# Flamingo block on one core: probabilities moved by ScalarE copies, x laid down in permuted column order

## The chip, the cores and the metric

One core of a Trainium2 chip runs the whole kernel. The metric is the device time of one execution in microseconds; less is better.

## The reference, cut to what matters

Eight batches of 100 query rows attend to 722 context rows of 2048 features (queries are the layer-normalised x, keys and values are the same context), then comes a linear layer with 6-bit packed weights:

```
def xattn(query, key):
    a = jnp.einsum('bqd,bkd->bqk', query, key)
    e = jax.nn.softmax(a, axis=-1)
    return jnp.einsum('bqk,bkd->bqd', e, key)
x = x + jnp.tanh(g_xattn[0]) * xattn(_layernorm(x), ctx_4096)          # x (8, 100, 2048), ctx (8, 722, 2048)
x = x + jnp.tanh(g_ffn[0]) * ffn(_layernorm(x), qweight, scale, zero, bias)   # 2048 -> 2048
```

All in f32.

## The kernel before

**Layout.** The context of a batch lies in `raw` as four pieces of 512 columns: piece g on partitions 32g to 32g+31, keys in 23 blocks of 32 along the free axis (six tiles of four blocks, `load_ctx`). Two batches fit.

**Scores.** VectorE turns 32x32 squares of `raw` into `rT` (`keys_turned`, L941), 16 steps of 768 elements a batch, in a ring of 5; TensorE multiplies each step with the turned queries `qT` (`scores`, L1090). A feature chunk c takes column 16j+c of each piece, so a square reads every sixteenth column, and `queries` (L1073) reads x in the same stride.

**Softmax and values.** `row_max` and `exps` give the probabilities `E`. `probs` turns them on TensorE in 23 overlapping pieces of 128 keys, one for each start of 32 keys, in five fills of a PSUM bank. ScalarE writes the high part to `ph`, VectorE the remainder (`probs_lo`). A value unit is two blocks: ScalarE makes `vhi` (L592), and `vlo` = raw - `vhi` comes from GpSimd (L534) or, for the units in `ON_VECTOR` (three of twelve, five in the last batch), from VectorE (L838). Five unit slots. `attend` (L1116) walks the 23 blocks and sums into four PSUM banks, one for each piece g, which needs the probabilities of a block on the partitions of every piece.

**Order.** Everything is written out by hand: in loop i TensorE does `scores(i + 1)`, with the turns of `E` for batch i between its steps, then `attend(i)`, with the queries of batch i+2 between its blocks. VectorE does `residual(i - 1)`, the rest of the transposes of batch i+1 with `probs_lo` and the statistics of the next x hooked in after given steps, `row_max`, the second norm's statistics, its `vlo` units, and five transposes ahead. ScalarE has `exps`, `vhi`, both norms and the copies out of PSUM in one written order.

**Loads.** SP issues all loads in one order: x of batch b (`next_x`, L351, into `xa`, after the queries of batch b-1 are turned), the finished rows `x1_out` (L360) and `rows_out` (L365, after `ln2_norm`), then the context tiles of batch b, each after the tile that it overwrites was used (`used` waits for its `vlo` units). x of batch 2 is issued by ScalarE (L685), ahead of `exps(0)`.

**End.** After `scores(LAST)` come `attend(LAST - 1)`, then `attend(LAST)` directly, with the first turns of the norm's rows (`normed`) and of the weights between blocks, then the linear layer. Those turns use the same two PSUM banks in a fixed order (`fill`): each waits until the copies before it, `rows_lo` on VectorE among them, have emptied the bank.

Of the kernel before, what the change touches and what calls it, by code (L numbers as in the profile page):

```python
# [19 lines left out]
def flamingo_block(nc, x, ctx_in, g_xattn, g_ffn, qweight, wscale, wzero, wbias, out):  # L20
# [30 lines left out]
    ON_VECTOR = [{7, 9, 11}] * LAST + [{1, 3, 5, 9, 11}]  # L51
# [11 lines left out]
    PARTS = [[NBLK - 3, NBLK - 2, NBLK - 1, 0, 1]] + [list(range(f, min(f + 5, NBLK - 3))) for f in range(2, NBLK - 3, 5)]  # L63
    PF = len(PARTS)
    P_ORDER = [list(range(PF))] * LAST + [[1, 2, 3, 0, 4]]
    assert PF == 5

# [11 lines left out]
    with ExitStack() as stack:  # L79
# [24 lines left out]
        E = sb("E", [P, 32 * NBLK + 96])  # L104
        ph = sb("ph", [P, 2, NBLK, R], F32R)
# [97 lines left out]
        s_vlo = [sem("s_vlo_pool"), sem("s_vlo_dve")]  # L203
# [41 lines left out]
        fill("P", LAST, 2, 1)  # L245
        fill("x", 0, 2)
        fill("P", LAST, 1, 3)
        fill("P", LAST, 1)
        fill("W", 0, 2)
        fill("P", LAST, 1, 4)  # L250
# [33 lines left out]
        def runs(parts):  # L284

            cuts = [i for i in range(len(parts)) if i == 0 or parts[i] != parts[i - 1] + 1] + [len(parts)]
            return [(parts[a], z - a) for a, z in zip(cuts, cuts[1:])]

# [16 lines left out]
        LO = {}  # L305
        for b in range(B):
            for u in range(UNITS):
                by = int(u in ON_VECTOR[b])
                LO[b, u] = by, 1 + sum(v[0] == by for v in LO.values())

        def lo_made(eng, b, u):

            by, count = LO[b, u]
            eng.wait_ge(s_vlo[by], count)
# [15 lines left out]
        def _(sp):  # L330
# [11 lines left out]
            def used(b, t):  # L342

                for u in (2 * t, 2 * t + 1):
                    lo_made(sp, b, u)
# [144 lines left out]
        def _(pool):  # L490
# [39 lines left out]
            def context_lo(b, u):  # L530
# [3 lines left out]
                pool.tensor_tensor(vlo[:, k, 0:n], keys, vhi[:, k, 0:n].bitcast(F32), ALU.subtract).then_inc(s_vlo[0], 1)  # L534

            def contexts_lo(b, units):
                for u in units:
                    if u not in ON_VECTOR[b]:
                        context_lo(b, u)
# [29 lines left out]
        def _(act):  # L569
# [39 lines left out]
            def exps(b):  # L609
# [6 lines left out]
                act.activation(E[0:R, 32 * NBLK:], scores[:, 0:96], ACT.Exp, **how)  # L616
                act.activation(E[0:R, 0:K], scores, ACT.Exp, accum_out=soft[0:R, b % 2, 1:2], **how).then_inc(s_exp, 1)

            def probs(b, f):
# [3 lines left out]
                at = 0  # L623
                for first, n in runs(PARTS[f]):
                    last = act.activation(ph[:, 0, first:first + n, :], T[k][:, at * R:(at + n) * R].rearrange("p (s r) -> p s r", r=R), ACT.Copy)  # L625
                    at += n
                last.then_inc(s_phi, 1)
# [57 lines left out]
            act.dma_start(xa[0:R, 0:D], x[2]).then_inc(s_xa, 16)  # L685
# [4 lines left out]
            for i in range(LAST):  # L690
                for f in range(PF):
                    probs(i, f)
                    if i >= 2 and f == 2:
                        ln2_norm(i - 2)
# [9 lines left out]
                else:  # L704
                    contexts_hi(i, range(6, 10))
                    probs(LAST, 1)
                    contexts_hi(i, range(10, UNITS))
                    probs(LAST, 2)
# [5 lines left out]
                    contexts_hi(LAST, range(1, 3))  # L714
                    probs(LAST, 3)
                    contexts_hi(LAST, range(3, SLOTS))
                    probs(LAST, 0)
            weights(0)
            probs(LAST, 4)
# [40 lines left out]
        def _(dve):  # L760
# [11 lines left out]
            def ln1_stats(b, c):  # L772
# [3 lines left out]
                elif c == 0:  # L776
                    dve.wait_ge(s_xa, 16 * b)
# [45 lines left out]
            def probs_lo(b, f):  # L823

                k, u = bank("P", b, f)
                dve.wait_ge(s_phi, PF * b + P_ORDER[b].index(f) + 1)
                at = 0
                for first, n in runs(PARTS[f]):
                    last = dve.tensor_tensor(ph[:, 1, first:first + n, :], T[k][:, at * R:(at + n) * R].rearrange("p (s r) -> p s r", r=R),  # L829
                                             ph[:, 0, first:first + n, :].bitcast(F32), ALU.subtract)  # L830
                    at += n
                last.then_inc(s_free[k], 1)

            def context_lo(b, u):

                k, n, keys = unit_at(b, u)
                dve.wait_ge(s_vhi, b * UNITS + u + 1)
                dve.tensor_tensor(vlo[:, k, 0:n], keys, vhi[:, k, 0:n].bitcast(F32), ALU.subtract).then_inc(s_vlo[1], 1)  # L838
# [16 lines left out]
            def unpack_piece(n, k):  # L855
# [3 lines left out]
                if k == 0:  # L859
                    dve.wait_ge(s_w[n % 2], 16 * (n // 2) + 16)  # L860
                    if n == 0:
                        for t in (2, 3):
                            lo_made(dve, LAST - 1, t)
# [66 lines left out]
            def keys_turned(b, steps, between={}):  # L930
                for s in steps:
# [8 lines left out]
                    keys = raw[:, b % 2, first // (4 * HALF), at:at + blocks * W].rearrange("p (k j c) -> p c k j", j=32, c=CH)  # L940
# [6 lines left out]
            dve.memset(E[:, K:32 * NBLK], 0.0).then_inc(s_epad, 1)  # L947
# [17 lines left out]
            for i in range(LAST):  # L965
                if i >= 1:
                    residual(i - 1)
                hooks = {6 + 2 * f: lambda f=f: probs_lo(i, f) for f in range(PF)}
# [6 lines left out]
                if i == 0:  # L975
                    hooks[5] = first_coef
# [9 lines left out]
            context_lo(LAST - 1, 7)  # L986
            context_lo(LAST - 1, 9)
# [273 lines left out]
```

## Time and profile before

| | us |
|---|---|
| runs shown | 650.53 and 664.50, median 657.52 |
| profiled execution | 652.0 |
| its span | 650.2 |
| TensorE / VectorE / ScalarE / GpSimd busy | 562.9 / 481.5 / 216.0 / 220.9 |

The span runs from the first to the last instruction of the profiled execution; 1.8 us of its time lie outside. Start-up and batch 0 fill the first 93 us, six more rounds of scores and attention follow up to 387 us, the last two attentions to 453 us, the linear layer the rest.

### The profile page before, as it was taken

Reading aid. Unit: us, or ns where it says so; the run is one execution under the profiler, and the core shown is the slowest. Engines: PE = TensorE matmul, PEld = TensorE weight load, DVE = VectorE, ACT = ScalarE, POOL = GpSimd, SP = SyncE. Lnnn points to the kernel's source line nnn. Section 1 sums busy time; section 2 is a strip of 40 time slices with the busy share of each in tenths; the row PEclk is TensorE's granted clock in tenths of the full one; section 3 lists DMA queues with packets and bytes.
Section 4 is the critical chain, followed back from the end, with each engine's and each line's share of the span. In section 5 each row is a group of like instructions: output and inputs, shape, how many; then the busy total and the mean of one; then the engine's idle time right before and its main releaser. Section 6 shows DMA issues by size and latency. Waiting matters only on the chain.

```text
span 650.2 us, 10397 instructions
## 1 busy us (share of the span) xinstructions
PE 562.9 (87%) x4270; PEld 335.6 (52%) x4270; DVE 481.5 (74%) x576; ACT 216.0 (33%) x278; POOL 220.9 (34%) x219
## 2 busy tenths in 40 slices
PE   5738699889889789789799586597999999999997
PEld 5614357457466356366456354465556444444445
DVE  5549577989979879879979588749585946753544
ACT  2201128137245245245255224475432222120000
POOL 2008019429449349349359209344100000000000
PEclk7868879999999999999999879789999999999999
DMA  8999718819479669679679732649683799993321
GB/s 200 218 246 227 170 52 191 238 41 217 144 181 196 203 169 198 198 183 209 202 170 207 197 102 98 243 147 287 238 266 101 173 191 151 266 197 92 85 70 38
DMA packets 58378, 113.82 MB, mean 175 GB/s; under 512 B 21966, under 2 KB 22222, under 8 KB 54046
## 3 DMA queue, kind: packets, MB, share of 16 engines
q1 hardware_dynamic: 41580, 108.13, 63.6%
q10 hardware_dynamic: 16750, 5.01, 6.9%
q8 instruction: 34, 0.56, 0.4%
q14 instruction: 14, 0.11, 0.1%
HBM read 89.26 MB, written 19.66 MB: 168 GB/s over the span
## 4 chain that ended last, share of the span: by engine, by line
PE 36%; DVE 32%; DMA 16%; ACT 6%; issue 5%; SPq 3%; POOL 0%; DVEq 0%; ACTq 0%
PE S L1176 16%; DVE rT L941 14%; DMA xa<-in_x 9%; DVE vlo L838 9%; PE pv L1176 8%; DMA raw<-in_ctx 4%; PE S L1090 4%; PE T L1059 3%; ACT vhi L592 3%; DMA raw<-in_L_ffn_qweight 2%; PE pv L1116 2%; SPq L335 2%; DVE stats L762 2%; DVE ph L829 2%; DVE xres L814 1%
## 5 line engine op out<-in xcount | busy, mean ns | idle before, releaser
L1090 PE MATMUL S<-rT,qT 128*100 128x338 f32 (+3 forms) x544 | 186.0, 486 | 57.8 <-DVE rT L941 54.5
L941 DVE STREAM_TRANSPOSE rT<-raw 128x768 f32<-128x768 f32 x129 | 184.6, 1461 | 26.2 <-DMA raw<-in_ctx 26.2
L534 POOL TENSOR_TENSOR vlo<-raw,vhi 128x1024 fp32r<-128x1024 f32 x70 | 178.2, 2575 | 32.5 <-ACT vhi L592 32.5
L1090 PEld LDWEIGHTS S<-rT,qT 128*100 128x100 f32 x544 | 87.6, 178 | 137.6 <-DVE rT L941 86.4
L1116 PE MATMUL pv<-vhi,ph 32*100 32x512 f32 (+1 forms) x736 | 125.0, 398 | 2.6 <-POOL vlo L534 2.6
L1116 PE MATMUL S<-vhi,ph 32*100 32x512 f32 (+1 forms) x736 | 126.2, 398 | 0.0
L592 ACT ACTIVATE vhi<-raw 128x1024 fp32r<-128x1024 f32 x96 | 94.8, 1020 | 17.4 <-PE S L1116 13.2
L838 DVE TENSOR_TENSOR vlo<-raw,vhi 128x1024 fp32r<-128x1024 f32 (+1 forms) x26 | 72.6, 2829 | 28.5 <-ACT vhi L592 28.5
L1176 PE MATMUL S<-raw 128*128 128x512 f16 x320 | 73.2, 385 | 3.3 <-issue 3.3
L1116 PE MATMUL S<-vlo,ph 32*100 32x512 f32 (+1 forms) x368 | 75.0, 390 | 0.0
L1116 PEld LDWEIGHTS pv<-vhi,ph 32*100 32x100 f32 (+1 forms) x736 | 63.5, 161 | 21.4 <-issue 4.6
L514 POOL TENSOR_SCALAR ln<-mr 100x1 f32<-100x1 f32 x16 | 5.6, 348 | 202.2 <-DVE mr L770 201.7
L1116 PE MATMUL pv<-vlo,ph 32*100 32x512 f32 (+1 forms) x368 | 74.2, 391 | 0.0
L625 ACT ACTIVATE ph<-T 128x500 fp32r<-128x500 f32 (+2 forms) x48 | 22.6, 488 | 143.9 <-PE T L1059 143.9
L1116 PEld LDWEIGHTS S<-vhi,ph 32*100 32x100 f32 (+1 forms) x736 | 64.8, 161 | 4.0
L1176 PEld LDWEIGHTS S<-raw 128*128 128x128 f16 x320 | 31.4, 99 | 40.7 <-ACT raw L574 3.5
L1176 PE MATMUL pv<-raw 128*128 128x512 f16 x192 | 42.6, 379 | 0.6 <-DVE late L919 0.6
L1059 PE MATMUL T<-ident,xa 100*128 100x100 f32 (+2 forms) x176 | 26.8, 301 | 11.5 <-DVE ph L829 6.0
L919 DVE TENSOR_TENSOR late<-S,consts 128x512 f32<-128x512 f32 (+2 forms) x19 | 12.8, 673 | 31.5 <-PE S L1176 31.5
L1116 PEld LDWEIGHTS pv<-vlo,ph 32*100 32x100 f32 (+1 forms) x368 | 32.0, 162 | 4.7
L1116 PEld LDWEIGHTS S<-vlo,ph 32*100 32x100 f32 (+1 forms) x368 | 32.5, 162 | 2.1
L656 ACT ACTIVATE xa<-raw 128x2048 f16<-128x2048 f16 x8 | 15.3, 1910 | 54.7 <-DVE raw L876 48.5
(108 smaller groups left out, 597.3 us busy)
## 6 DMA issues: line engine op xcount, KB each, us to landing
raw<-in_ctx SPq DMA_DIRECT2D x160, 256.0 KB, 7.6
raw<-in_L_ffn_qweight SPq DMA_DIRECT2D x16, 768.0 KB, 9.5
rows_scratch<-xres SPq DMA_DIRECT2D x8, 800.4 KB
xres<-in_x SPq DMA_DIRECT2D x8, 800.0 KB
x_scratch<-xres SPq DMA_DIRECT2D x8, 800.0 KB
late<-x_scratch SPq DMA_DIRECT2D x24, 256.0 KB, 7.3
out_y<-late SPq DMA_DIRECT2D x23, 256.0 KB, 4.0
xa<-in_x SPq DMA_DIRECT2D x6, 800.0 KB
```

The costliest lines, as they stand in the source:

```text
L335: sp.dma_start(tile_at(b, t)[32 * g:32 * g + 32, 0:whole * W].rearrange("i (k e) -> i k e", k=whole), ctx_in[b, first:last, g * W:(g + 1) ...
L534: pool.tensor_tensor(vlo[:, k, 0:n], keys, vhi[:, k, 0:n].bitcast(F32), ALU.subtract).then_inc(s_vlo[0], 1)
L592: act.activation(vhi[:, k, 0:n], keys, ACT.Copy).then_inc(s_vhi, 1)
L625: last = act.activation(ph[:, 0, first:first + n, :], T[k][:, at * R:(at + n) * R].rearrange("p (s r) -> p s r", r=R), ACT.Copy)
L656: act.activation(wn[n % 2], unp[n % 2].rearrange("p j g -> p (j g)").bitcast(F16), ACT.Copy, bias=-float(BIAS16)).then_inc(s_wn, 1)
L762: dve.bn_stats(stats[0:R, k, c, :], src[0:R, c * 512:(c + 1) * 512]).then_inc(s_stat[k], 1)
L838: dve.tensor_tensor(vlo[:, k, 0:n], keys, vhi[:, k, 0:n].bitcast(F32), ALU.subtract).then_inc(s_vlo[1], 1)
L941: dve.transpose(rT[:, step % RING, 0:n * blocks * 32], keys[:, c:c + n]).then_inc(s_keys, 1)
L1059: last = pe.transpose(dst(T[k]), src, ident[0:n, 0:n])
L1090: last = pe.matmul(into[0:R, g, begin:begin + width], qT[:, c + e, :], rT[:, step % RING, e * blocks * 32:e * blocks * 32 + width], start= ...
L1116: last = pe.matmul(pv[g][0:R, :], ph[32 * g:32 * g + r, p, (block - g) % NBLK, :], v[32 * g:32 * g + r, k, h * W:(h + 1) * W], start=(bloc ...
L1176: last = pe.matmul(ACC[(j + k) % NA][0:r, cols], xT[m][:, h, c, :], WT[nb % 2][:, c, cols], start=(c == 0 and h == 0), stop=(c == CH - 1 a ...
```

## The change

1. **Probabilities.** `E` is turned in six pieces of 128 keys without overlap, in two fills of three. The high part and the remainder go to copy 0 of `ph`; then ten ScalarE copies (`MOVES`, each 32 or 64 partitions x 1200 elements) write the three copies shifted by 32, 64 and 96 partitions. For the last batch VectorE makes them, ten of 600 elements after each fill. `attend` waits for them at block 0 (in the last batch also at block 12). The small second `Exp` is gone.
2. **Values.** `ON_VECTOR` is gone: GpSimd makes every `vlo`.
3. **x.** From batch 1 on, x is loaded with its columns permuted, four DMAs of 100 rows x 16 runs of 32 columns for each batch, where it was one DMA of whole rows. Chunk c is then 32 neighbouring columns of each piece, so the transposes of batches 1 to 7 read runs of 32 and the queries read 128 neighbouring columns.
4. **Order.** The turns of `E` move to steps 1 and 2 of `scores`, `probs_lo` to steps 5 and 6, `ln2_norm` behind the copies; the end is rewritten to match.

```
-    PARTS = [[NBLK - 3, NBLK - 2, NBLK - 1, 0, 1]] + [list(range(f, min(f + 5, NBLK - 3))) for f in range(2, NBLK - 3, 5)]
+    PF = 2
+    PT = NT // PF
-        E = sb("E", [P, 32 * NBLK + 96])
-        ph = sb("ph", [P, 2, NBLK, R], F32R)
+        E = sb("E", [P, NT * P])
+        ph = sb("ph", [P, Q, 2, NT, R], F32R)
+        def load_x(eng, b):
+            for g in range(Q):
+                eng.dma_start(xa[0:R, 0:D].rearrange("r (c g j) -> r g c j", g=Q, j=32)[:, g],
+                              x[b].rearrange("r (g c j) -> r g c j", g=Q, j=32)[:, g]).then_inc(s_xa, 16)
+        MOVES = [(c, dst, n, (dst + 32 * c) % P) for c in range(1, Q) for n in (64 if c == 2 else 32,) for dst in range(0, P, n)]
-                sp.dma_start(xa[0:R, 0:D], x[b]).then_inc(s_xa, 16)
+                load_x(sp, b)
-                act.activation(E[0:R, 32 * NBLK:], scores[:, 0:96], ACT.Exp, **how)
+            def copy_probs(b):
+                for f in range(PF):
+                    k, u = bank("P", b, f)
+                    act.wait_ge(s_free[k], u + 1)
+                for c, dst, n, src in MOVES:
+                    act.activation(ph[dst:dst + n, c], ph[src:src + n, 0].bitcast(F32), ACT.Copy).then_inc(s_copied, 1)
-            act.dma_start(xa[0:R, 0:D], x[2]).then_inc(s_xa, 16)
+            load_x(act, 2)
             exps(0)
...
                 for f in range(PF):
                     probs(i, f)
-                    if i >= 2 and f == 2:
-                        ln2_norm(i - 2)
+                copy_probs(i)
+                if i >= 2:
+                    ln2_norm(i - 2)
                 exps(i + 1)
...
+            def copy_last_probs(f):
+                k, u = bank("P", LAST, f)
+                dve.wait_ge(s_free[k], u + 1)
+                tiles = slice(PT * f, PT * (f + 1))
+                for c, dst, n, src in MOVES:
+                    dve.tensor_copy(ph[dst:dst + n, c, :, tiles, :], ph[src:src + n, 0, :, tiles, :].bitcast(F32)).then_inc(s_copied_last, 1)
...
+                    keys = raw[:, b % 2, first // (4 * HALF), at:at + blocks * W]
+                    keys = keys.rearrange("p (k c j) -> p c k j" if b else "p (k j c) -> p c k j", j=32, c=CH)
...
-                hooks = {6 + 2 * f: lambda f=f: probs_lo(i, f) for f in range(PF)}
+                hooks = {5 + f: lambda f=f: probs_lo(i, f) for f in range(PF)}
...
-                    for u in sorted(ON_VECTOR[i]):
-                        context_lo(i, u)
                     keys_turned(i + 2, range(RING))
+            unpack(1)
+            probs_lo(LAST, 0)
+            rows_lo(0, 0)
+            copy_last_probs(0)
+            residual(LAST - 1)
             probs_lo(LAST, 1)
...
+            copy_last_probs(1)
+            ln2_stats(LAST - 1)
             rows_lo(0, 1)
-            ln2_stats(LAST - 1)
             rows_lo(1, 0)
...
+                    if block % (4 * PT) == 0:
+                        written("P", b, block // (4 * PT))
+                        if b == LAST:
+                            pe.wait_ge(s_copied_last, len(MOVES) * (block // (4 * PT) + 1))
+                        elif block == 0:
+                            pe.wait_ge(s_copied, len(MOVES) * (b + 1))
...
-                scores(i + 1, {5 + 2 * f: lambda f=f: probs(i, f) for f in range(PF)})
+                scores(i + 1, {1 + f: lambda f=f: probs(i, f) for f in range(PF)})
```

## Rows read from the trace of the kernel before

**Rows 1.** Windows, one per round: length, engine busy (count), clock, DMA share, GB/s.

```profile
93.30:140.20 46.90, 42.61 (x383) 26.71 (x383) 40.30 (x38) 19.43 (x26) 25.58 (x18) 1.00 0.65 162
140.20:186.80 46.60, 42.71 (x383) 27.68 (x387) 42.68 (x43) 21.43 (x28) 27.52 (x26) 1.00 0.66 167
186.80:235.20 48.40, 42.76 (x383) 27.51 (x383) 42.84 (x42) 21.42 (x28) 27.37 (x26) 1.00 0.81 193
235.20:283.90 48.70, 42.76 (x383) 26.07 (x387) 42.76 (x43) 21.44 (x28) 27.47 (x26) 1.00 0.78 188
283.90:331.40 47.50, 42.71 (x383) 27.55 (x387) 42.85 (x43) 21.43 (x28) 27.44 (x26) 1.00 0.80 200
```

**Rows 2.** Chain that ended last, 186 to 236 us: start, length, what.

```profile
193.81 5.34 DVE vlo L838 x2
...
199.67 2.91 DVE vlo L838
...
205.85 16.25 DMA xa<-in_x
...
222.13 0.69 DVE stats L762
...
233.81 1.40 PE S L1090 x4
```

**Rows 3.** Timelines of GpSimd, TensorE and SP in that round: start, length, engine, line.

```profile
189.98 2.41 POOL L534 TENSOR_TENSOR vlo<-raw,vhi 128x1024 fp32r<-128x1024 f32 x1 [1.17 <-ACT vhi L592]
...
205.39 6.70 PE L1090 MATMUL S<-rT,qT 128*100 128x384 f32 x20
...
224.50 0.28 SPq L365 DMA_DIRECT2D rows_scratch<-xres  x1
```

**Rows 4.** Windows of the DMA queue's stretches, columns as in Rows 1.

```profile
116.60:120.60 4.00, 2.42 (x12) 1.27 (x10) 4.00 (x6) 0.65 (x2) 4.00 (x2) 1.00 0.65 219
193.80:216.00 22.20, 21.04 (x208) 13.93 (x201) 22.20 (x17) 11.14 (x15) 21.54 (x16) 1.00 0.98 202
216.40:221.00 4.60, 3.18 (x14) 1.67 (x13) 3.16 (x4) 0.59 (x1) 0.21 (x1) 1.00 0.66 197
```

**Rows 5.** The page's DMA queues: packets, MB, share of 16 engines' span.

```profile
q1 hardware_dynamic: 41580, 108.13, 63.6%
q10 hardware_dynamic: 16750, 5.01, 6.9%
```

**Rows 6.** Groups by form, 236 to 284 us: busy, mean ns.

```profile
L941 DVE STREAM_TRANSPOSE rT<-raw 128x768 f32<-128x768 f32 x16 | 23.3, 1477 | 2.0 <-DMA raw<-in_ctx 2.0
L592 ACT ACTIVATE vhi<-raw 128x1024 fp32r<-128x1024 f32 x11 | 11.2, 1055 | 1.4 <-PE S L1116 1.3
L762 DVE BATCH_NORM_STATS2 stats<-xa 100x6 f32<-100x512 f32 x4 | 2.7, 675 | 0.0
L814 DVE SCALAR_TENSOR_TENSOR xres<-S,soft,xres 100x512 f32<-100x512 f32 x2 | 1.4, 739 | 0.0
L793 DVE TENSOR_REDUCE soft<-S 100x1 f32<-100x722 f32 x2 | 1.8, 910 | 1.2 <-PE S L1090 1.2
```

**Rows 7.** Chain that ended last, the start-up.

```profile
18.33 0.43 SPq L335
...
20.76 2.98 SPq L335
...
27.64 13.77 DMA raw<-in_ctx
...
60.56 19.34 DMA xa<-in_x
```

**Rows 8.** Timelines of GpSimd and VectorE in `attend(LAST - 1)`.

```profile
392.11 1.23 DVE L838 TENSOR_TENSOR vlo<-raw,vhi 128x1024 fp32r<-128x1024 f32 x1 [1.58 <-ACT vhi L592]
393.94 9.39 POOL L534 TENSOR_TENSOR vlo<-raw,vhi 128x1024 fp32r<-128x1024 f32 x4
394.88 9.53 DVE L838 TENSOR_TENSOR vlo<-raw,vhi 128x1024 fp32r<-128x1024 f32 x1 [1.54 <-ACT vhi L592]
```

More of the change, by code:

```diff
@@ L244, in flamingo_block @@
                 fill("q", i + 2, 4)
-        fill("P", LAST, 2, 1)
+        fill("P", LAST, 1)
         fill("x", 0, 2)
-        fill("P", LAST, 1, 3)
-        fill("P", LAST, 1)
+        fill("P", LAST, 1, 1)
         fill("W", 0, 2)
-        fill("P", LAST, 1, 4)
         fill("x", 0, 2, 2)
@@ L303, in landed, with probabilities @@
             eng.wait_ge(s_raw[b % 2][t], 16 * transfers(t) * (b // 2 + 1))
[L305 to L309, printed above, removed]
         def lo_made(eng, b, u):
-            by, count = LO[b, u]
-            eng.wait_ge(s_vlo[by], count)
+            eng.wait_ge(s_vlo, b * UNITS + u + 1)
+        def probabilities(g, block, part):
+            return ph[32 * g:32 * g + (32 if block < NBLK - 1 else REST), (block - g) % Q, part, block // 4, :]
         def unit_at(b, u):
@@ L342, in used @@
             def used(b, t):
-                for u in (2 * t, 2 * t + 1):
-                    lo_made(sp, b, u)
+                lo_made(sp, b, 2 * t + 1)
                 sp.wait_ge(s_keys, BASE[b] + (FIRST_HALF[b] if t < HALF else len(STEPS[b])))
@@ L533, in context_lo @@
                 pool.wait_ge(s_vhi, b * UNITS + u + 1)
-                pool.tensor_tensor(vlo[:, k, 0:n], keys, vhi[:, k, 0:n].bitcast(F32), ALU.subtract).then_inc(s_vlo[0], 1)
+                pool.tensor_tensor(vlo[:, k, 0:n], keys, vhi[:, k, 0:n].bitcast(F32), ALU.subtract).then_inc(s_vlo, 1)
             def contexts_lo(b, units):
                 for u in units:
-                    if u not in ON_VECTOR[b]:
-                        context_lo(b, u)
+                    context_lo(b, u)
             def row_sums(m):
@@ L622, in probs @@
                 act.wait_ge(s_turned[k], u + 1)
[L623 to L627, printed above, removed]
+                act.activation(ph[:, 0, 0, PT * f:PT * (f + 1), :], T[k][:, 0:PT * R].rearrange("p (t r) -> p t r", r=R), ACT.Copy).then_inc(s_phi, 1)
+            def copy_probs(b):
[4 more added lines that the diff above has]
+                    act.activation(ph[dst:dst + n, c], ph[src:src + n, 0].bitcast(F32), ACT.Copy).then_inc(s_copied, 1)
             def rows_hi(m, half):
@@ L825, in probs_lo @@
                 k, u = bank("P", b, f)
[L826 to L838, printed above, removed]
+                dve.wait_ge(s_phi, PF * b + f + 1)
+                tiles = slice(PT * f, PT * (f + 1))
+                dve.tensor_tensor(ph[:, 0, 1, tiles, :], T[k][:, 0:PT * R].rearrange("p (t r) -> p t r", r=R),
+                                  ph[:, 0, 0, tiles, :].bitcast(F32), ALU.subtract).then_inc(s_free[k], 1)
+            def copy_last_probs(f):
+                k, u = bank("P", LAST, f)
+                dve.wait_ge(s_free[k], u + 1)
+                tiles = slice(PT * f, PT * (f + 1))
+                for c, dst, n, src in MOVES:
+                    dve.tensor_copy(ph[dst:dst + n, c, :, tiles, :], ph[src:src + n, 0, :, tiles, :].bitcast(F32)).then_inc(s_copied_last, 1)
             def rows_lo(m, half):
@@ L861, in unpack_piece @@
                     if n == 0:
-                        for t in (2, 3):
-                            lo_made(dve, LAST - 1, t)
+                        lo_made(dve, LAST - 1, 3)
                     if 2 <= n < 2 * RT + 2:
@@ L1072, in queries @@
                     pe.wait_ge(s_q, b + NCH)
-                    turn("q", b, f, [(at(j, R), xa[0:R, 4 * f + j:D:CH], R) for j in range(4)])
+                    turn("q", b, f, [(at(j, R), xa[0:R, (4 * f + j) * P:(4 * f + j + 1) * P] if b else xa[0:R, 4 * f + j:D:CH], R) for j in range(4)])
             def scores(b, between={}):
@@ L1096, in probs @@
                 pe.wait_ge(s_exp, b + 1)
-                turn("P", b, f, [(at(j, R), E[0:R, 32 * s:32 * s + P], R) for j, s in enumerate(PARTS[f])])
+                if b == 0:
+                    pe.wait_ge(s_epad, 1)
+                turn("P", b, f, [(at(j, R), E[0:R, (PT * f + j) * P:(PT * f + j + 1) * P], R) for j in range(PT)])
             def attend(b, between={}):
@@ L1105, in attend @@
                     final = block == NBLK - 1
-                    for f, parts in enumerate(PARTS):
-                        if block == (parts[0] if f else 0):
-                            written("P", b, f)
+                    if block % (4 * PT) == 0:
[4 more added lines that the diff above has]
+                            pe.wait_ge(s_copied, len(MOVES) * (b + 1))
                     if h == 0:
@@ L1115, in attend @@
                                 pe.wait_ge(s_x1, (b - 1) * NCH + g + 1)
-                            last = pe.matmul(pv[g][0:R, :], ph[32 * g:32 * g + r, p, (block - g) % NBLK, :],
+                            last = pe.matmul(pv[g][0:R, :], probabilities(g, block, p),
                                              v[32 * g:32 * g + r, k, h * W:(h + 1) * W],
```

51 lines of the change are left out of this document (12 added, 39 removed).

## Prediction

> **What bounds the kernel now.** I read the time round by round first. A round runs from one row maximum to the next; it takes 46.6 to 48.7 us, and no engine is busy for all of it: TensorE and VectorE 42 to 43 us each, GpSimd 27, ScalarE 21 [rows 1]. TensorE's clock is granted in full there. So I followed the chain of waits through one round [rows 2]. Attention starts at 186.8; VectorE's three `vlo` units end at 202.6; SP, which waits for them, then issues the last context pieces and x at 205.85; x lands 16.25 us later, and its statistics, the transposes queued behind them and a last group of matmuls end the round at 235.2. Scores begin at 205.4 [rows 3]. So attention takes 18.6 us and scores 29.8, and in that round the 29.8 hang on VectorE's order and on x.
>
> Then the queue that x stands in. From 193.8 to 216.0 the DMA engines are 98% busy with context and the residual's x; x moves from 216.4 to 221.0 [rows 4]. In that stretch the share is 0.66 at 197 GB/s: one transfer of 100 rows keeps 10 of the 16 engines busy. The three later rounds have a DMA share near 0.80, the first two 0.65, with no finished rows to store yet [rows 1]; there x moves as early as 116.6 to 120.6 [rows 4], about 5 us after scores begin, against 11 us in the later ones. VectorE bounds the first kind of round; in the second the queue is nearly level with it.
>
> **The change part by part.** *Transposes.* 16 a round at 1.48 us [rows 6]. The trace has no transpose of neighbouring columns. Ends: 1.48 (nothing gained) and the rate of VectorE's other f32 reads: 512 neighbouring elements 0.675 us, 722 in 0.910, so about 0.96 for 768 [rows 6]. I take 0.96, since other operations of this engine move about one element a cycle and the stride is what differs: 8 us of VectorE a round. The Trainium skill (Advanced Engine Details and Errata, Memory Cachelines) says that SBUF is read in 16-byte lines and that a new line for each access costs; one f32 in each 64 bytes is that case, and the trace fits it without showing the cause.
>
> *`vlo` and probabilities.* VectorE loses three `vlo` units (8.25 us [rows 2]) and 17 of 23 pieces of `probs_lo`. GpSimd makes 12 units at 2.35 us (9.39 for four [rows 8]), the last one half: 27 us a round, five of them ahead during scores. In attention it becomes the pace-setter: unit 5 about 5.6 us after the start (the subtraction at 189.98 ends there now [rows 3]), six and a half more at 2.35, two last blocks: 19.8 us against 18.6, so +1.2 a round. The ten ScalarE copies: 1.055 us for 1024 elements [rows 6] makes 1.24 for 1200, 12.4 us a round. They can start some 5.5 us into scores (residual, two transposes, two `probs_lo`) and end at 18, before attention begins; ScalarE's 21 busy us of a 47 us round [rows 1] leave the room, so I cost them at nothing. Were scores to shrink below 18 us, each copy would show in full. `ln2_norm` and `rows_out` now stand behind them, about 19.7 us into scores, where they stood before (the issue at 224.5 was 19.1 in [rows 3]).
>
> *Scores, if only engines counted.* VectorE: residual 4 x 0.74, 11 transposes 10.6, two `probs_lo` pieces of 300 elements 0.9 at the rate of those reads, statistics 4 x 0.675 [rows 6]: 17 us. TensorE: 64 matmul records at 0.335 [rows 3], 21.4, and six turns: 22. With attention 19.8, no round can fall below 41.8.
>
> *The x load.* Each batch's x becomes four DMAs with 1,600 runs of 128 bytes each, 640 runs on each of ten engines. What a 128-byte run costs no row shows. Lower end, by bytes on the plain queue: 63.6% of 16 engines' 650 us over 108 MB is 61 ns a KB [rows 5], so 8 ns a run, 5 us a load, as now. Upper end, by packets on the queue of small ones (mostly transposed pieces of some 300 bytes): 6.9% of the same over 16,750 packets is 43 ns [rows 5], 40 without the 8 KB packets among them; 640 of them are 25.6 us. I take 16 ns, nearer the lower end, since that is the queue and the kind of copy in question: X = 10.2 us a load. The Trainium skill (DMA: Bandwidth & Descriptors, Why small descriptors are slow) counts three cycles of overhead on each packet beside one for each 32 bytes; seven for four would be an estimate of 8.8 us, and the total below would be some 7 us less. No run here has shown it.
>
> After x has landed there remain: the first piece of statistics 0.7, six transposes 5.8, two more pieces 1.2, the last matmuls 1.4, together 9.1. A round is then start of x + X + 9.1 + 19.8:
> - the two early rounds: 5.1 + 10.2 + 9.1 + 19.8 = 44.2 against 46.7: -2.5 each, -5;
> - the three later ones: 10.6 + 10.2 + 9.1 + 19.8 = 49.7 against 48.2: +1.5 each, +4.5;
> - the round to 387 us has no x load and waits for weights: 0.
>
> What VectorE wins is spent in waiting for x: what is late next is the queue.
>
> *Start-up.* x of batch 1 stands in SP's queue before the second half of batch 0's context, whose landing ends the chain at 41.4 [rows 7]: +5 (ends 0 and +20). x of batch 2 is issued by ScalarE in front of `exps(0)`, and lands at 79.9 [rows 7]. SP's issue of a context piece takes 0.43 us, but up to 2.98 when the queue is full [rows 7]; 640 runs an engine will fill it, and ScalarE would stand there, with `exps(0)`, the turns at step 1 of scores, and so TensorE, behind it. If it doesn't block, x lands 5 us later and the shorter rest behind it takes that back: 0. If it blocks until x is nearly in, 15 steps of scores come after that: +12, more if its packets take turns with SP's. I take +9.
>
> *End.* GpSimd makes all units of the last two attentions, which follow each other; VectorE loses eight units, but gets 20 copies of 600 elements. Beside GpSimd's subtraction a VectorE subtraction took 9.53 us, as long as GpSimd's four in a row; alone it took 1.23 [rows 8]. A copy may thus cost from 0.6 us to one subtraction of 2.35. `rows_lo(0, 1)` is queued behind the second ten and the second norm's statistics, and the turns of weights between blocks 3 and 5 need the bank that it empties: 5 to 14 us of stalled attention, less what the missing `vlo` waits give back. Ends -5 and +14, I take +6.
>
> Sum on the profiled execution: 652.0 - 5 + 4.5 + 5 + 9 + 6 = 671.5. That execution is 5.5 below the median of the two runs shown, which lie 14 us apart; I keep 671.
>
> **The rivals.** *A. The runs cost their bytes only* (X = 5). Early rounds fall to TensorE's floor 41.8 (-10 together), later ones to 44.5 (-11), start-up +3, end 0: 634. For it: at full load the queue moves 2 KB pieces at the same rate for each byte as 8 KB rows. Against: no piece here is as short. This is the faster side.
>
> *B. Each run costs what the small packets of the other queue cost* (X = 25.6): early rounds 59.6 (+26), later ones 65 (+51), start-up +40, end +6: 775. From X = 8.7, some 14 ns a run, each later round is longer than before. For it: these are the only small packets in the trace. Against: theirs is another kind of copy.
>
> *C. The transposes don't speed up*, so the change doesn't do what it says. Six transposes behind x take 8.4 instead of 5.8: +2.6 in five rounds and at start-up, 671.5 + 16 = 687. For it: unlike the plain reads that I took the rate from, these also turn squares. Against: the stride is the only odd thing about them.
>
> *D. Not slower: x off the chain.* If the queue's service gets shorter because `vlo` and context no longer bunch, x starts in the later rounds as early as in the first two (5.1): 44.2, -4 for each of three; start-up without blocking, +5: 671.5 - 16.5 - 9 = 646. The share of 0.98 before x [rows 4] speaks against it.
>
> **How the numbers follow.** Forecast (X from 7 to 14, 648 to 690): 0.42. A 0.24, B 0.15, C 0.11, D 0.08. A measurement of this kernel tells about 2% from no change: below 639 is faster, above 665 slower. Faster: most of A, 0.19. Within: the rest of A, D, and the lower part of the forecast, 0.30. Slower: the rest, 0.51. Range: it takes in A at its end, 633, and reaches into B up to X = 18 (722). Forecast's own: 648 to 690.
>
> **What would show it.** Transposes of batches 1 to 7 near 0.96 us, of batch 0 still near 1.4. No `vlo` on VectorE, GpSimd busy some 250 us. VectorE idle for DMA before the statistics of x, about 6 us in an early round. Attention near 20 us. ScalarE's issue of x many us long, `exps(0)` after it. VectorE's last copies longer than 0.6 us. I am wrong if x lands as early as before (then A), if the runs cost 30 ns or more (B), or if the wait stands at the copies or `vlo` in attention instead.

## The result, and the profile after

The changed kernel takes 1.0373 times the time of the kernel before, 95% interval 1.034 to 1.0407: slower, as forecast (671 us against 652 is 1.03). Its median is 687.01 us of 11 runs, that of the kernel before 650.1 of 10; the profiled execution took 700.6, with a span of 697.9. Nine of the 11, this one among them, are 8 us or more longer than the other two, and in this one a delay lies in the linear layer, which the change doesn't touch (TensorE waits there 15.8 us for a late piece of the weights), so ratios leave the longer executions out. What follows reads the stages ahead of that layer.

Three stages per kernel carry the account: start-up to the row maximum of batch 1, six rounds to the last row maximum, and the end, up to the first matmul of the linear layer. The windows of the kernel before, six rounds and end (columns as in [rows 1]):

```profile
93.30:386.70 293.40, 259.77 (x2278) 163.95 (x2282) 253.72 (x249) 126.57 (x166) 162.35 (x141) 0.98 0.74 180
386.70:453.60 66.90, 49.35 (x671) 35.03 (x671) 49.75 (x61) 38.22 (x48) 35.53 (x30) 0.90 0.52 182
```

The same of the changed kernel, then its six rounds one by one, which answer to [rows 1]:

```profile
113.30:398.60 285.30, 245.30 (x2176) 149.58 (x2178) 141.01 (x206) 185.46 (x196) 182.73 (x152) 0.95 0.80 185
398.60:477.60 79.00, 48.40 (x655) 34.61 (x656) 59.26 (x73) 36.43 (x43) 51.07 (x38) 0.83 0.43 150
...
113.30:155.00 41.70, 39.38 (x366) 24.50 (x370) 21.73 (x32) 29.07 (x31) 27.86 (x14) 1.00 0.71 165
155.00:195.20 40.20, 38.85 (x366) 24.48 (x369) 23.98 (x35) 31.29 (x33) 31.44 (x31) 1.00 0.67 155
195.20:248.10 52.90, 42.07 (x366) 24.56 (x366) 24.02 (x35) 31.27 (x33) 30.70 (x27) 0.94 0.85 195
248.10:298.40 50.30, 42.33 (x366) 25.75 (x370) 24.02 (x35) 31.27 (x33) 32.51 (x35) 0.93 0.84 197
298.40:347.00 48.60, 41.56 (x366) 25.34 (x370) 24.04 (x36) 31.28 (x33) 31.04 (x28) 0.93 0.85 192
347.00:398.60 51.60, 41.10 (x366) 24.95 (x368) 23.21 (x35) 31.28 (x33) 29.18 (x20) 0.93 0.82 196
```

VectorE's work in the rounds fell from 254 to 141 us and the rounds gave back 8 us of it. The first two are short (TensorE is busy for nearly all of 40.2 us); from the third on they are as long as before or longer. Start-up lost 20 us (93.3 to 113.3) and the end 12.1; less the 8.1 given back that makes 24, which is the loss.

The page's groups and queues of the changed kernel, which answer to [rows 5, 6]:

```profile
q1 hardware_dynamic: 79560, 108.13, 63.3%
...
L534 POOL TENSOR_TENSOR vlo<-raw,vhi 128x1024 fp32r<-128x1024 f32 x96 | 218.3, 2308 | 38.1 <-ACT vhi L591 38.1
...
L939 DVE STREAM_TRANSPOSE rT<-raw 128x768 f32<-128x768 f32 x129 | 125.2, 1008 | 105.9 <-DMA raw<-in_ctx 98.5
...
L629 ACT ACTIVATE ph<-ph 32x1200 fp32r<-32x1200 f32 (+1 forms) x70 | 84.1, 1201 | 19.3 <-DVE ph L827 17.7
```

The mean of the transposes holds batch 0, still strided; the groups by form in the round from 248 us on have the others alone, 951 ns against 1477 [rows 6]:

```profile
L939 DVE STREAM_TRANSPOSE rT<-raw 128x768 f32<-128x768 f32 x16 | 14.6, 951 | 14.7 <-DMA raw<-in_ctx 14.7
```

But VectorE's idle time ahead of them is now 106 us, nearly all of it for context. A copy of the probabilities takes 1.20 us, a `vlo` unit 2.31.

Start-up, the chain that ended last (answers to [rows 7]):

```profile
33.70 8.30 DMA raw<-in_ctx
...
60.01 22.86 ACTq L317
82.87 0.03 issue
82.90 6.63 ACTq L317
...
91.39 1.05 ACT E L615 x2
```

The context of batch 0 has landed at 42.0, against 41.4 [rows 7]. Then ScalarE stands in its issue of x for 32 us (four DMAs, of which the chain shows the two longest), and `exps(0)`, which began at 64.7, begins at 91.4.

The chain of the third round (answers to [rows 2]):

```profile
201.13 13.03 POOL vlo L534 x6
...
221.38 11.34 SPq L317
...
234.22 5.07 DMA xa<-in_x
...
239.32 0.69 DVE stats L761
...
240.95 7.16 PE S L1076 x24
```

The round began at 195.2. GpSimd's six units end 19 us into it; before, the three of VectorE ended 15.8 in [rows 2]. SP's context issues then take 6.8 us instead of 3.2 (single ones up to 2.57), so that the issue of x begins 25.8 us into the round instead of 19.0. It holds SP for 15.4 us, and from its begin to the landing of x 18.3 us pass, against 16.25 before. x has landed 44.1 us into the round, against 35.3 before, and 8.8 us follow, against 13.1: 4.5 us longer, as the windows say.

The end, timelines of VectorE and GpSimd (answers to [rows 8]):

```profile
411.46 8.94 DVE L866 TENSOR_SCALAR raw<-raw 128x512 uint16<-128x512 uint16 x1 [8.98 <-DMA raw<-in_L_ffn_qweight]
...
428.01 13.16 DVE L836 CAST ph<-ph 32x600 fp32r<-32x600 f32 x10
...
444.35 4.93 DVE L836 CAST ph<-ph 32x600 fp32r<-32x600 f32 x10
...
404.81 15.24 POOL L534 TENSOR_TENSOR vlo<-raw,vhi 128x1024 fp32r<-128x1024 f32 x7
...
430.36 10.00 POOL L534 TENSOR_TENSOR vlo<-raw,vhi 128x1024 fp32r<-128x1024 f32 x4 [7.58 <-ACT vhi L591]
```

The second ten copies take 4.9 us, 0.49 each, with GpSimd idle; the first ten 13.2, beside GpSimd's four units. The first piece of `unpack(1)` takes 8.94 us and ends when GpSimd's seven units do.

### The profile page after: what moved, and what is told of

It is laid out like the page before. It is cut to its first block, busy times and chain, and to the rows that moved or that the text cites. A ratio compares the mean times of both kernels' runs of the same rounds, so it can differ in the third digit from the quotient of the medians.

```text
span 697.9 us, 10143 instructions
## 1 busy us (share of the span) xinstructions
PE 546.2 (78%) x4134; PEld 319.2 (46%) x4134; DVE 367.0 (53%) x538; ACT 282.6 (40%) x308; POOL 258.7 (37%) x245
## 4 chain that ended last, share of the span: by engine, by line
PE 39%; POOL 14%; DMA 13%; SPq 11%; DVE 10%; ACT 5%; ACTq 5%; issue 2%; DVEq 0%
PE S L1167 14%; PE S L1076 12%; POOL vlo L534 12%; PE pv L1167 7%; SPq L317 7%; DMA raw<-xa 5%; ACTq L317 4%; DMA xa<-in_x 4%; SPq L336 3%; DMA raw<-in_L_ffn_qweight 3%; PE T L1045 2%; PE pv L1107 2%; DVE stats L761 2%; ACT vhi L591 2%; DVE ph L836 2%
## 5 line engine op out<-in xcount | busy, mean ns | idle before, releaser
L534 POOL TENSOR_TENSOR vlo<-raw,vhi 128x1024 fp32r<-128x1024 f32 x96 | 218.3, 2308 | 38.1 <-ACT vhi L591 38.1
L1076 PE MATMUL S<-rT,qT 128*100 128x338 f32 (+3 forms) x544 | 178.6, 485 | 48.5 <-DVE rT L939 47.2
L939 DVE STREAM_TRANSPOSE rT<-raw 128x768 f32<-128x768 f32 x129 | 125.2, 1008 | 105.9 <-DMA raw<-in_ctx 98.5
L1076 PEld LDWEIGHTS S<-rT,qT 128*100 128x100 f32 x544 | 93.1, 182 | 123.7 <-DVE rT L939 57.5
L1107 PE MATMUL pv<-vhi,ph 32*100 32x512 f32 (+1 forms) x736 | 129.6, 406 | 11.5 <-POOL vlo L534 11.5
L1107 PE MATMUL S<-vhi,ph 32*100 32x512 f32 (+1 forms) x736 | 129.8, 406 | 0.0
L629 ACT ACTIVATE ph<-ph 32x1200 fp32r<-32x1200 f32 (+1 forms) x70 | 84.1, 1201 | 19.3 <-DVE ph L827 17.7
L1107 PEld LDWEIGHTS pv<-vhi,ph 32*100 32x100 f32 (+1 forms) x736 | 64.1, 163 | 40.2 <-POOL vlo L534 19.3
L1167 PE MATMUL pv<-raw 128*128 128x512 f16 x192 | 44.2, 389 | 15.8 <-DMA raw<-xa 15.8
L1167 PEld LDWEIGHTS pv<-raw 128*128 128x128 f16 x192 | 19.0, 100 | 39.7 <-issue 19.2
L1045 PE MATMUL T<-ident,xa 100*128 100x100 f32 (+2 forms) x176 | 23.3, 279 | 14.9 <-DVE ph L827 9.5
L761 DVE BATCH_NORM_STATS2 stats<-xa 100x6 f32<-100x512 f32 x32 | 21.3, 664 | 25.9 <-DMA xa<-in_x 25.9
```

The costliest lines, as they stand in the source:

```text
L629: act.activation(ph[dst:dst + n, c], ph[src:src + n, 0].bitcast(F32), ACT.Copy).then_inc(s_copied, 1)
L761: dve.bn_stats(stats[0:R, k, c, :], src[0:R, c * 512:(c + 1) * 512]).then_inc(s_stat[k], 1)
L939: dve.transpose(rT[:, step % RING, 0:n * blocks * 32], keys[:, c:c + n]).then_inc(s_keys, 1)
L1045: last = pe.transpose(dst(T[k]), src, ident[0:n, 0:n])
L1076: last = pe.matmul(into[0:R, g, begin:begin + width], qT[:, c + e, :], rT[:, step % RING, e * blocks * 32:e * blocks * 32 + width], start= ...
L1107: last = pe.matmul(pv[g][0:R, :], probabilities(g, block, p), v[32 * g:32 * g + r, k, h * W:(h + 1) * W], start=(block == 0 and a == 0), s ...
```

## The experiments

Stages in us from the profiled executions, by the row maxima and the first matmul of the linear layer; ratios to the kernel before, timed beside each:

| kernel | start-up | six rounds | end | ratio, interval |
|---|---|---|---|---|
| before | 93.3 | 293.4 | 66.9 | |
| changed | 113.3 | 285.3 | 79.0 | 1.0373 (1.034 to 1.0407) |
| 1 x of batch 2 by SP | 93.2 | 284.4 | 79.0 | 1.0274 (1.0217 to 1.033) |
| 2 x in whole rows | 90.0 | 289.8 | 79.0 | 1.0151 (1.011 to 1.0193) |
| 3 layout of before | 86.0 | 295.4 | 79.3 | 1.0215 (1.0121 to 1.0309) |
| 4 before, layout part alone | 109.7 | 285.2 | 66.9 | 1.0139 (1.0039 to 1.024) |
| 5 before, transposes of runs | 90.7 | 276.1 | 66.8 | 0.9761 (0.9687 to 0.9835) |
| 6 = 2, rows stored later | 90.2 | 294.4 | 79.0 | 1.0293 (1.0181 to 1.0405) |
| 7 = 2, other order at the end | 90.4 | 286.5 | 78.4 | 1.0105 (0.996 to 1.0249) |
| 8 = 6 and 7 | 86.4 | 298.1 | 78.2 | 1.0347 (1.0262 to 1.0433) |
| 9 = 2, `vlo` shared | 88.8 | 286.0 | 84.4 | 1.0125 (1.0049 to 1.0201) |
| 10 = 5, `vlo` on GpSimd | 91.1 | 279.8 | 70.2 | 0.9841 (0.9769 to 0.9913) |
| 11 = 5 again | 86.4 | 277.9 | 68.2 | 0.974 (0.9682 to 0.9799) |
| 12 = 2, `ln2_norm` first | 90.9 | 277.0 | 78.9 | 0.9871 (0.9731 to 1.0011) |

Kernels that share their code in a stage (2 and 7, 5 and 11, 6 and 8) differ there by up to 4.3 us, so a difference of 4 us in start-up or the rounds shows nothing. The ends of kernels with the same code there lie within 1.4 us.

**1. x of batch 2 by SP.**

```
-            load_x(act, 2)
...
-                if b >= 3:
-                    next_x(b)
+                next_x(b)
+                if b >= 3:
                     x1_out(b - 3)
```

> The changed kernel, but x of batch 2 is issued by SP (in its loop, in front of the context pieces of that batch) and no longer by ScalarE ahead of exps(0). Theory 1 (the loss comes from x in runs of 128 bytes: at start-up its issue holds ScalarE for 32 us, later x lands late): exps(0) comes back from 91 us to near 65, the row maximum of batch 1 from 113 to 95 to 99, and the whole is 12 to 18 us below the changed kernel (about 658 against 673). Theory 2 (the loss comes from GpSimd making every vlo unit, from the ten copies of the probabilities and from VectorE's copies at the end; start-up is only shifted, since the early rounds give it back): within 4 us of the changed kernel.

Start-up is back at 93.2 and the linear layer begins 21 us earlier (456.6 against 477.6). The rounds stay as short, so the early rounds had not been paying for start-up: theory 2's reading of it falls. The whole was expected 12 to 18 us below the changed kernel; the ratio fell by only 0.01, some 6 us. TensorE waited 6.5 us for weights in this kernel's linear layer too, and that layer took 206 us against 197 in the kernel before.

**2. x in whole rows, transposes of runs kept.** The queries are turned by four small matmuls in place of one transpose, each into 32 rows of PSUM:

```
-                eng.dma_start(xa[0:R, 0:D].rearrange("r (c g j) -> r g c j", g=Q, j=32)[:, g], ...
+            eng.dma_start(xa[0:R, 0:D], x[b]).then_inc(s_xa, 16)
...
+                    if pos:
+                        last = pe.matmul(dst(T[k]), src, ident[0:n, 0:n], start=True, stop=True, tile_position=(0, pos[0]))
```

> The changed kernel, but x is loaded in whole rows by one DMA, and the queries are turned in pieces of 32 columns into four column groups of TensorE (64 small matmuls by the identity a batch in place of 16 transposes), so that the transposes of the context still read runs of 32. Theory 1 (the runs of 128 bytes are the loss): the row maximum of batch 1 is back near 93, the rounds fall to 41 to 45 us where they were 40 to 53, only the end stays 12 us longer than before: 630 to 645, faster than the kernel before by 1 to 3 per cent. Theory 2 (vlo on GpSimd, copies): 662 or more, since all of that is still there.

Between the two: start-up 90.0 as theory 1 said, early rounds 40.6 and 40.5, but later ones of 46 to 59. Without short runs the rounds are no shorter than the changed kernel's. Something in the rest of the change holds them, and VectorE waits in them for context:

```profile
DVE rT L937 <- DMA raw<-in_ctx: 94.7, 10, 19.2
```

95 us from 140 us to 386 us, against 70.1 in the changed kernel and 8.1 in the one before. How much of such a wait costs time is another question (12).

**3. The changed kernel with x and transposes of before.**

```
-                load_x(sp, b)
+                sp.dma_start(xa[0:R, 0:D], x[b]).then_inc(s_xa, 16)
...
-                    keys = keys.rearrange("p (k c j) -> p c k j" if b else "p (k j c) -> p c k j", j=32, c=CH)
+                    keys = keys.rearrange("p (k j c) -> p c k j", j=32, c=CH)
```

> The changed kernel with x and the transposes of the kernel before (whole rows, one DMA, every sixteenth column): what is left of the change is vlo on GpSimd alone, the probabilities in two pieces with copies. Theory 1: near the kernel before or a little faster, 640 to 655 (VectorE loses 8 us of vlo a round, the end costs 12). Theory 2: the loss is here, 662 or more.

2% slower, nearer to theory 2. The part of the change that is not layout loses by itself, 12 us at the end and nothing won in the rounds; start-up is 7 us shorter, which was not followed.

**4. The layout part alone on the kernel before.** With the transposes and the queries' columns as in the change, and

```
-                sp.dma_start(xa[0:R, 0:D], x[b]).then_inc(s_xa, 16)
+                load_x(sp, b)
...
-            act.dma_start(xa[0:R, 0:D], x[2]).then_inc(s_xa, 16)
+            load_x(act, 2)
```

> The kernel before with only the layout part of the change: x in four DMAs of runs of 128 bytes, transposes that read runs of 32 columns; vlo shared, probabilities without copies. Theory 1: start-up is 18 to 20 us longer, early rounds gain 3 to 6, the last rounds gain nothing, the end is as before: 655 to 668, slower. Theory 2: the layout is all gain (8 us of VectorE a round), 620 to 648.

Theory 1: early rounds 5.6 and 6.1 us shorter, later ones not, the end as before; start-up 16 us longer, where 18 to 20 were expected. Its windows:

```profile
109.70:394.90 285.20, 257.84 (x2278) 167.24 (x2282) 206.06 (x248) 125.60 (x166) 162.17 (x141) 0.93 0.80 185
394.90:461.80 66.90, 49.89 (x671) 36.44 (x671) 49.32 (x61) 38.30 (x48) 34.80 (x30) 0.90 0.52 179
```

The six rounds are those of the changed kernel to 0.1 us: with x in short runs, copies and `vlo` cost the rounds nothing more that rows like these could show.

**5 and 11. Transposes of runs alone.** The kernel before, the queries as in 2, and

```
-                    keys = raw[...].rearrange("p (k j c) -> p c k j", j=32, c=CH)
+                    keys = keys.rearrange("p (k c j) -> p c k j" if b else "p (k j c) -> p c k j", j=32, c=CH)
```

> The kernel before with transposes of the context that read runs of 32 columns and with nothing else of the change: x stays in whole rows by one DMA, the queries are turned in pieces of 32 columns (64 small matmuls a batch). If VectorE were what bounds every round: six rounds of 41 to 43 us, 615 to 625 in all. If the context is what the later rounds wait for (VectorE's wait for context was 8 us between the second and the last row maximum of the kernel before, 20 in the one with x in runs, 95 in the one with whole rows): two early rounds near 41, the later ones 46 to 50 as before, 636 to 646 in all.

> Again the kernel before with transposes of runs of 32 columns alone, on the chip of the two runs beside it, timed in more rounds: undisturbed 626 to 635, faster than the kernel before by 2 to 3.5 per cent. If its lowest times of the first run (627 to 634) were chance: 640 or more.

Between the two expectations of the first run (early rounds of 42, later ones of 45 to 49), and faster than both kernels: by 2.6% than the one before (2.0 to 3.2). It's the one part of the change that gains, 16 to 17 us in the rounds, here with small matmuls in place of the permuted x. The rounds, of the second of these runs:

```profile
86.40:128.50 42.10, 41.97 (x495) 27.85 (x499) 32.42 (x38) 19.59 (x26) 25.32 (x18) 1.00 0.79 181
128.50:170.30 41.80, 41.73 (x495) 27.82 (x499) 34.62 (x43) 21.60 (x28) 27.47 (x26) 1.00 0.65 164
170.30:217.90 47.60, 43.94 (x495) 28.54 (x499) 34.83 (x43) 21.70 (x28) 27.38 (x26) 0.96 0.79 194
217.90:262.60 44.70, 42.48 (x495) 27.70 (x499) 34.77 (x42) 21.59 (x28) 27.35 (x26) 1.00 0.86 211
```

TensorE bounds the first two (42.0 busy of 42.1). Beside this kernel, 4 shows the price of the short runs: 19 to 23 us at start-up and 7 to 9 in the rounds, 4% in the ratio.

**6. The store of finished rows later.** In 2, SP stores finished rows, which waits for ScalarE's `ln2_norm`, ahead of the next context. Here it goes behind the first half of it:

```
-                if b >= 4:
-                    rows_out(b - 4)
                 for t in range(HALF):
                     used(b - 2, t)
                     load_ctx(b, t)
                 if b >= 4:
+                    rows_out(b - 4)
                     next_xres(b - 2)
```

> As the run with x in whole rows, but SP issues the store of finished rows (which waits for ScalarE's ln2_norm, now behind the ten copies) after the first half of the next batch's context instead of in front of it. Theory H (head of the line: context stands in SP's queue behind a store that waits, while the DMA engines run empty): the later rounds fall from 46 to 58 us to 42 to 47, the last row maximum from 379.8 to 360 to 366, 638 to 645 in all. Theory Q (the bytes bound the later rounds, the DMA share being 0.77 to 0.86 there): within 3 us of the run with x in whole rows, 655 to 661.

Longer than 2, by 4.6 us in the rounds (8 repeats it), so neither theory. The edit made a wait of its own: `next_xres` needs the stored rows to have landed, and SP now stood there (its waits over the six rounds):

```profile
SPq L354 <- DMA rows_scratch<-xres: 37.6, 5, 8.2
```

The wait moved down the queue and the second half of the context stood behind it. H was not tested by this.

**7. Another order at the end.**

```
-            unpack(1)
             probs_lo(LAST, 0)
+            residual(LAST - 1)
             rows_lo(0, 0)
             copy_last_probs(0)
-            residual(LAST - 1)
             probs_lo(LAST, 1)
+            unpack(1)
+            rows_lo(0, 1)
             copy_last_probs(1)
```

> As the run with x in whole rows, with another order on VectorE at the end: the residual, the first ten copies and their piece of the probabilities go ahead of unpack(1), which waited 9 us for weights and then took 13 beside GpSimd; the second ten go behind unpack(1) and rows_lo(0, 1). Theory 1 (the 12 us more between the last row maximum and the linear layer are VectorE's copies and what they are queued behind): 79 us become 66 to 70, 645 to 650 in all. Rival (GpSimd's pace with all units of the last two attentions sets it): 79 stays within 2 us, 656 to 660.

78.4: this order doesn't help. That is the rival's number, but 10 speaks against the rival: with every unit on GpSimd its end takes 70.2. `unpack(1)` became short (0.50 us for the piece that took 9), but now both tens of copies lie beside GpSimd:

```profile
403.72 11.31 DVE L834 CAST ph<-ph 32x600 fp32r<-32x600 f32 x10
...
423.09 11.07 DVE L834 CAST ph<-ph 32x600 fp32r<-32x600 f32 x10
...
398.64 11.60 POOL L532 TENSOR_TENSOR vlo<-raw,vhi 128x1024 fp32r<-128x1024 f32 x5
...
420.63 2.40 POOL L532 TENSOR_TENSOR vlo<-raw,vhi 128x1024 fp32r<-128x1024 f32 x1 [10.39 <-ACT vhi L589]
```

The first copy of the first ten took 6.84 us and ended when GpSimd's five units did. And the edit left one thing in place: VectorE still does `probs_lo(LAST, 1)` behind the first ten copies, and TensorE's turns of the weights wait for the PSUM bank that it empties (the longest such wait of run 2, then of the kernel before):

```profile
PE T L1135 <- DVE ph L825: 11.8, 1, 11.8
...
PE T L1143 <- DVE ph L829: 4.1, 1, 4.1
```

It is 10.6 us in the changed kernel, 10.2 in this run and 2.2 in 10, which has no copies. So this run tests only a part of the order.

**8. Both edits, of 6 and of 7.**

> Both of the last two edits on the run with x in whole rows. If both H and theory 1 hold the two gains add: 625 to 635, faster than the kernel before by 2.5 to 4 per cent. If Q holds and theory 1 too: 644 to 650, level with it. If neither: 655 to 660.

Worse than each alone in the rounds (298), for the reason of 6.

**9 and 10. `vlo` apart from the copies.** 9 is 2 with `ON_VECTOR` and `context_lo` of before; 10 is 5 with

```
-    ON_VECTOR = [{7, 9, 11}] * LAST + [{1, 3, 5, 9, 11}]
+    ON_VECTOR = [set()] * B
```

> As the run with x in whole rows, but vlo is shared again between GpSimd and VectorE as in the kernel before (7, 9 and 11, at the last batch 1, 3, 5, 9 and 11); the probabilities keep their two pieces and the copies. Six rounds took 289.8 us there and 276.1 in the kernel before with transposes of runs alone; from the last row maximum to the linear layer 79.0 and 66.8. Theory V (GpSimd's pace with all vlo units lengthens attention, and SP, which waits for vlo, issues the context later): rounds 274 to 280 and an end of 67 to 70, 631 to 638 in all. Theory C (the copies and the coarser pieces of the probabilities are the loss): rounds 286 to 291, an end of 75 to 80, 652 to 660.

> The kernel before with transposes of runs (x in whole rows, probabilities without copies) and every vlo unit on GpSimd. Theory V: rounds 286 to 291, an end of 75 to 80, 650 to 658 in all. Theory C: rounds 275 to 279, an end of 66 to 69, 628 to 635. If vlo costs the rounds and the copies cost the end: rounds 286 to 291 with an end of 67 to 70, about 640 to 645.

Nearest to theory C in both: the rounds of 9 lie in it, its end and both stages of 10 a little above. Windows of 10:

```profile
91.10:370.90 279.80, 261.47 (x2950) 170.32 (x2954) 154.05 (x231) 127.64 (x166) 183.60 (x159) 0.97 0.77 189
370.90:441.10 70.20, 49.25 (x671) 34.41 (x672) 44.19 (x57) 38.36 (x48) 50.47 (x38) 0.88 0.49 169
```

All `vlo` on GpSimd costs 2 to 4 us in each stage, some 1% in all, at the edge of what these runs tell. From 10 to 2 the probabilities change, with the order that comes with them (parts 1 and 4 of the change): 10.0 us more in the rounds and 8.8 at the end. In 9 the rounds lose 8 to 10 against 5 and 11 in the same way; its end of 84 has an order of VectorE's work that neither kernel has, and is no price of `vlo`.

**12. `ln2_norm` ahead of the copies.** In 2 ScalarE and SP do this in the third round (timelines):

```profile
206.34 12.23 ACT L627 ACTIVATE ph<-ph 32x1200 fp32r<-32x1200 f32 x10 [5.15 <-DVE ph L825]
218.60 2.10 ACT L603 ACTIVATE xres<-xres,shift,mr 100x2048 f32<-100x2048 f32 x1
...
220.81 0.28 SPq L363 DMA_DIRECT2D rows_scratch<-xres  x1
221.19 1.69 SPq L334 DMA_DIRECT2D raw<-in_ctx  x2
```

The next context begins to be issued 3.3 us before the row maximum at 224.5; in 11 it began at 211.7, 6.2 before the one at 217.9. The edit:

```
+                if i >= 2:
+                    ln2_norm(i - 2)
                 copy_probs(i)
-                if i >= 2:
-                    ln2_norm(i - 2)
```

> As the run with x in whole rows, but ScalarE does ln2_norm ahead of the ten copies instead of behind them. There the store of finished rows was issued 1.0 to 3.7 us before the row maximum of its round (6.6 to 7.1 in the kernel before with transposes of runs alone), with the next context behind it in SP's queue, and VectorE waited 95 us for context. Theory H (the copies cost the rounds because ln2_norm, the rows store and so the next context stand behind them): the store is issued 10 us earlier or more, the wait for context shrinks to 30 us or less, the six rounds fall from 289.8 us to 276 to 281 and the whole to 643 to 650. Rival (the copies cost by their own time on ScalarE, or by the coarser turns): the store is issued earlier, and the six rounds stay at 286 to 291.

The third round of 12:

```profile
195.87 2.09 ACT L603 ACTIVATE xres<-xres,shift,mr 100x2048 f32<-100x2048 f32 x1
...
198.07 12.23 ACT L627 ACTIVATE ph<-ph 32x1200 fp32r<-32x1200 f32 x10
...
198.07 0.28 SPq L363 DMA_DIRECT2D rows_scratch<-xres  x1
198.45 13.94 SPq L334 DMA_DIRECT2D raw<-in_ctx  x8
```

Copies as long as before, context issued 20 us ahead of the row maximum at 218.6, and the rounds fall by 12.8 us to 277.0: theory H. One expectation missed: VectorE still waits 62.6 us for context, where 30 were expected. Run 10 has nearly the same wait, without copies and with rounds of 279.8:

```profile
DVE rT L942 <- DMA raw<-in_ctx: 58.1, 8, 11.2
```

In 11 it is 7.4 us, with rounds of 277.9: a VectorE without `vlo` waits for context at hardly any cost to the rounds. What 12 doesn't show is how much of its 12.8 us is the price of the copies. Its later stores go out 19 to 22 us ahead of the row maximum, those of 10 only 7 to 13, and no run moved `ln2_norm` forward in a kernel without the copies.

## Why the prediction was right

The forecast (671.5 on the profiled execution) was the likeliest case, and its reason holds in part: ScalarE stands behind the issue of x, and in the three later rounds what VectorE wins is spent in waiting for x. But the second early round doesn't hang on x at all, and 12.1 us of the loss lie at the end, where x has no part. Up to the linear layer the changed kernel is 24.0 us behind; the sum said 19.5. That it came so near is in part luck, for each term is off by 3 to 7 us, in both directions:

| term | forecast | measured |
|---|---|---|
| two early rounds | -5 | -11.6 |
| three later rounds | +4.5 | +7.2 |
| last round | 0 | -3.7 |
| start-up | +14 | +20.0 |
| end | +6 | +12.1 |

- *Transposes*: 0.96 us forecast, 0.951 measured; rival C is out. Runs 5 and 11 show what they are worth by themselves: 2.6%.
- *x*: 16 ns a run forecast. While little but x moved (the last two of these windows) the rows read

```profile
226.00:234.00 8.00, 4.11 (x12) 1.89 (x12) 3.51 (x6) 6.00 (x5) 2.39 (x2) 0.93 0.64 149
234.00:238.00 4.00, 3.79 (x7) 2.15 (x8) 1.02 (x2) 3.90 (x5) 0.00 (x0) 0.50 0.74 117
90.00:94.00 4.00, 1.52 (x5) 1.14 (x6) 0.27 (x1) 1.56 (x4) 0.00 (x0) 0.50 0.66 104
```

so 0.74 of 16 engines at 117 GB/s is 13.0 ns for 128 bytes, and the last row gives the same: on the prediction's ten engines X = 8.3 us instead of 10.2 (0.74 of 16 is nearer twelve; 819 KB at 117 GB/s take 7.0). The prices of rivals A (8 ns) and B (40 ns) are out; so is D, since x ends the chain of each of the three later rounds. The Trainium skill (DMA: Bandwidth & Descriptors, Why small descriptors are slow) counts three cycles of overhead on a packet beside one for each 32 bytes: for 128 bytes that is seven where the bytes alone are four, and with the prediction's 8 ns by bytes an estimate of 14 ns. This case's windows agree with it within 1 ns.
- *Early rounds*: the step that failed is that they would hang on x. X was shorter, and the floor that TensorE sets (forecast 41.8; the second round took 40.2, with TensorE busy for 38.9) took over. The chain of the first still ends with x, but 1 and 2 have early rounds of 40.3 to 40.6 with short runs and without, so x cost it some 1 us.
- *Later rounds*: that x keeps its place 10.6 us into scores failed. It landed 44.1 us into the round shown, forecast 40.6. Against the kernel before, its issue began 6.8 us later, because the context ahead of it is released (3.2) and issued (3.6) later, and its own way from there was 2.0 longer; the 9.1 behind it measured 8.8. Attention took 20.1 us there (195.2 to 215.3), forecast 19.8; that sum comes out with five and a half units behind unit 5, not the six and a half of its text.
- *Start-up*: ScalarE's block was the right mechanism, sized at half: forecast 9, it gave 19 of the 20, which run 1 takes back. x of batch 1 cost 0.6 where 5 were forecast.
- *Copies "costed at nothing"*: right in the changed kernel as far as rows tell (4 has the same rounds), but not for the reason given. In the round shown they began 12.6 us behind attention, not 5.5 (227.9 against 215.3), and `rows_out` behind them went out at 242.4, 27 us behind attention, where 19.7 were forecast. SP was busy with x and the store behind it until 238.0, which covers most of that. With x in whole rows parts 1 and 4 cost 10 us (10 against 2), and 12 points to the route that the prediction declared safe: `ln2_norm` and `rows_out` behind the copies.
- *End*: +12.1, inside the ends of -5 and +14, but the stall stands elsewhere than forecast. TensorE waits 10.6 us for `probs_lo(LAST, 1)` behind the first ten copies (4.1 before), and only 1.2 for the `rows_lo` that the prediction named. 10 gives 3.3 of the 12.1 to `vlo` on GpSimd and 2 the other 8.8 to parts 1 and 4; TensorE's wait, 2.2 us in 10 and 11.8 in 2, says where. The first ten took 13.2 us beside GpSimd and the second 4.9, so the slowing could be up to 8 us of it, an estimate. That is argued and not shown: no run moved these copies to another engine, or `probs_lo(LAST, 1)` ahead of them.

What stays open is the last round (-3.7 where 0 was forecast), whose wait for weights no run changed, and whether the late weights of the linear layer have to do with the change. Short runs and copies are not needed for them: 10 has neither, and TensorE waits there 6.2 us for a piece of the weights.

## What to carry to other kernels

Split a change into its parts before judging it: here the transposes of runs, by themselves, gain 2.6%, and what came with them loses more. Before an engine's free time is given to new work, follow what is queued behind that work, through the other queues, to the data of the next round. A DMA of many short runs can cost its issuer more than the DMA engines (32.0 and 15.4 us here behind other transfers, where X is 8.3; 6.8 and 5.9 in the two early rounds); put it on the engine that nobody waits for, or let the reader do the permuting (the small matmuls cost TensorE some 1.4 us of a round: 42.0 us busy in the first of 11, 40.6 in that of 4). At the end of a kernel, look for what stands in the written order between a piece of work and the bank that it empties.

## What was not expected of the hardware

The issue of 6,400 runs of 128 bytes held ScalarE for 32.0 us and SP for 15.4 in the third round (6.8 and 5.9 in the first two), against 0.32 for x in whole rows in run 2. A VectorE copy that takes 0.47 us took 2.50 beside GpSimd's subtractions (three of the first ten in run 2) and 6.84 (the first in run 7), and a piece of `unpack(1)` 8.94 instead of 0.50. Where they stand under a run of GpSimd's units, the last two ended when the run did. And a wait of TensorE can be paid twice: behind ScalarE's block, in which TensorE stood, its granted clock is 0.50, the 1.2 GHz level, and the first four matmuls of 384 columns take 2.77 us (from 93.04) where four took 1.50 before it (from 59.97). In the windows above it is busy for 4.1 of 8 us, waiting for transposes, and then the clock is 0.50 too, though there the wait for x covers it; each later round of the changed kernel has a mean of 0.93 or 0.94, where the kernel before has 1.00 [rows 1].
